# Expert-choice layer: biases outside the tiles, ranks by scans, and one buffer for all results

## What was changed

The bias b2 is no longer put into the output of every tile by a product of its own. At the end one product per 128 tokens multiplies the kept gates with a table of biases, and VectorE adds that to the kept sum of input and shared part.

The ranks are no longer worked out with tokens on the partitions. The transposed scores, which have one pair of an expert and a block of 128 tokens on each of 128 partitions, are compared with the threshold; scans along the rows count within a partition, and small bfloat16 products with 0 and 1 (or -1) tables count across partitions.

A list's places and its gates are made by two separate groups of products with a flag each. A tile is turned two tiles ahead of its product instead of one, with three copies kept instead of two, and rows are fetched six tiles ahead instead of four. The shared expert's products for three quarters of the tokens are spread over the 16 search steps, and those of the last quarter stand between the steps of the ranking and listing.

All results go into one buffer in DRAM, and each scatter waits for the one before it. The end loads that one buffer. The tables tri and ones are no longer loaded for this layer; the bias table grows to 128 x 16 x 128.

```diff
-FETCH_AHEAD = 4
+FETCH_AHEAD = 6
 GOT_RING = 8
+TILE_RING = 3
 HID_RING = 3
 RESULT_RING = 4
+SUMS = 1
...
-            ("bs2", [C, 1], F32), ("b2", [1, CH_EXPERTS, C], F32), ("sums", [P, 5, P], F32),
+            ("bs2", [C, 1], F32), ("b2", [P, TT, C], F32), ("sums", [P, 7, P], BF16),
...
             sp.wait_ge(zeroed, 1)
-            for n in range(2):
+            for n in range(SUMS):
                 sp.dma_start(sums_dram[n].rearrange("(p t) c -> p t c", p=P),
                              zero[:, :].unsqueeze(1).to_broadcast([P, TT + SPARE_ROWS // P, C])).then_inc(sums_zeroed, 16)
             sp.wait_ge(rows_kept, B)
             sp.dma_start(rows_dram.rearrange("(p t) c -> p t c", t=TT), rows[:, :, :]).then_inc(rows_stored, 16)
-            for n in range(2):
-                sp.wait_ge(scattered[n], 16 * ((CH_TILES + 1 - n) // 2))
+            sp.wait_ge(scattered[0], 16 * CH_TILES)
             for i in range(B):
-                for n in range(2):
+                for n in range(SUMS):
...
                 pool.wait_ge(result_ready, g + 1)
-                wait(pool, scattered[g % 2], 16 * (g // 2))
+                wait(pool, scattered[0], 16 * g)
                 nc.gpsimd.indirect_dma_start(
-                    out=sums_dram[g % 2], out_offset=bass.IndirectOffsetOnAxis(ap=put_at[:, g:g + 1], axis=0),
+                    out=sums_dram[0], out_offset=bass.IndirectOffsetOnAxis(ap=put_at[:, g:g + 1], axis=0),
                     in_=results[:, g % RESULT_RING, :], in_offset=None, compute_op=ALU.add) \
-                    .then_inc(scattered[g % 2], 16)
+                    .then_inc(scattered[0], 16)
...
             pool.wait_ge(rows_stored, 16)
-            pool.wait_ge(sums_zeroed, 32)
+            pool.wait_ge(sums_zeroed, 16 * SUMS)
...
-            def make_list(k):
+            def make_places(k):
                 wait(pe, chosen_ready, k + 1)
+                wait(pe, places_listed, k)
+                for j in range(LIST_TILES):
+                    last = nc.tensor.matmul(list_ps[:, j, :], chosen[:, k % 2, j * P:(j + 1) * P], ranks[:, :],
+                                            start=True, stop=True)
+                last.then_inc(list_ps_ready, 1)
+
+            def make_gates(k):
                 wait(pe, gates_listed, k)
                 for j in range(LIST_TILES):
-                    mine = chosen[:, k % 2, j * P:(j + 1) * P]
-                    nc.tensor.matmul(list_ps[:, j, :], mine, ranks[:, :], start=True, stop=True)
-                    last = nc.tensor.matmul(gates_ps[:, j, :], mine, gatesT[:, :], start=True, stop=True)
-                last.then_inc(list_ps_ready, 1)
+                    last = nc.tensor.matmul(gates_ps[:, j, :], chosen[:, k % 2, j * P:(j + 1) * P], gatesT[:, :],
+                                            start=True, stop=True)
+                last.then_inc(gates_ps_ready, 1)
...
-                nc.tensor.matmul(up_ps[g % 2][:, :], tileT[:, g % 2, :],
+                nc.tensor.matmul(up_ps[g % 2][:, :], tileT[:, g % TILE_RING, :],
...
             def down(g):
                 e = expert_of(g)
                 wait(pe, result_ready, g)
-                nc.tensor.matmul(out_ps, ones[0:1, :], b2[:, bass.ds(e, 1), :], start=True, stop=False)
                 for m in range(HT):
                     wait(pe, gelu_ready, HT * g + m + 1)
                     last = nc.tensor.matmul(out_ps, hid[:, g % HID_RING, m * P:(m + 1) * P],
-                                            w2[:, bass.ds(e, 1), m, :], start=False, stop=(m == HT - 1))
+                                            w2[:, bass.ds(e, 1), m, :], start=(m == 0), stop=(m == HT - 1))
                 last.then_inc(down_ready, 1)
...
+            def shared_product(n):
+
+                if n < HT:
+                    shared_up(0, n)
+                elif n < HT * (2 * SEARCHED - 1):
+                    i, half = divmod(n - HT, 2 * HT)
+                    if half % 2 == 0:
+                        shared_up(i + 1, half // 2)
+                    else:
+                        shared_down(i, half // 2)
+                else:
+                    shared_down(SEARCHED - 1, n - HT * (2 * SEARCHED - 1))
+
+            SEARCHED = B - 1
+            PRODUCTS = 2 * HT * SEARCHED
+            for s in range(SEARCH_STEPS):
+                count_all(s)
+                for n in range(PRODUCTS * s // SEARCH_STEPS, PRODUCTS * (s + 1) // SEARCH_STEPS):
+                    shared_product(n)
+                if s == 1:
+                    wait(pe, scores_ready, 1)
+                    nc.tensor.transpose(gatesT_ps, by_expert[:, :, :], core.ident[:, :]).then_inc(scores_turned, 1)
+                if s == 2 or s == 3:
+                    turn_rows(s)
+            wait(pe, w_loaded, W_LOADED)
+            wait(pe, ties_counted, 1)
+            for n in range(2):
+                last = nc.tensor.matmul(limit_ps, sums[:, n, :], counts[:, n:n + 1], start=(n == 0), stop=(n == 1))
+            last.then_inc(ties_summed, 1)
+            shared_up(B - 1, 0)
+            wait(pe, counted, 1)
+            wait(pe, scores_kept, 1)
+            nc.tensor.matmul(count_ps, sums[:, 2, :], counts[:, 2:3], start=True, stop=True).then_inc(summed, 1)
+            wait(pe, tiles_ready, 1)
+            for n in range(2):
+                nc.tensor.matmul(bounds_ps[:, n:n + 1], sums[:, 3 + n, :], counts[:, 2:3], start=True, stop=False)
+                last = nc.tensor.matmul(bounds_ps[:, n:n + 1], sums[:, 5 + n, :], tiles[:, :], start=False, stop=True)
+            last.then_inc(bounds_ready, 1)
+            shared_up(B - 1, 1)
+            shared_up(B - 1, 2)
+            wait(pe, rows_kept, B)
+            make_places(0)
+            make_gates(0)
+            shared_up(B - 1, 3)
             shared_down(B - 1, 0)
-            wait(pe, equal_ready, 1)
-            wait(pe, scores_kept, 1)
-            for n, weights in enumerate((tri, ones)):
-                last = nc.tensor.matmul(places_ps[:, n, :, :], weights[:, :], equal[:, :, :], start=True, stop=True)
-            last.then_inc(places_ready, 1)
+            make_places(1)
             for m in range(1, HT):
                 shared_down(B - 1, m)
-            wait(pe, w_loaded, W_LOADED)
-            wait(pe, mask_ready, 1)
-            nc.tensor.matmul(ranks_ps, mask[:, :, :], tri[:, :], start=True, stop=True).then_inc(ranks_ready, 1)
-            wait(pe, rows_kept, B)
-            wait(pe, counted, 1)
-            nc.tensor.matmul(count_ps, sums[:, 0, :], own_count[:, :], start=True, stop=True).then_inc(summed, 1)
-            wait(pe, tiles_ready, 1)
-            for n in range(2):
-                nc.tensor.matmul(bounds_ps[:, n:n + 1], sums[:, 1 + n, :], own_count[:, :], start=True, stop=False)
-                last = nc.tensor.matmul(bounds_ps[:, n:n + 1], sums[:, 3 + n, :], tiles[:, :], start=False, stop=True)
-            last.then_inc(bounds_ready, 1)
-            make_list(0)
-            make_list(1)
             wait(pe, shared_gelu_ready, HT * B)
+            turn(0)
+            turn(1)
+            make_gates(1)
             wait(pe, y_copied, B)
-            turn(0)
             for g in range(CH_TILES + 2):
                 if g < CH_TILES:
                     up(g)
                 if g >= 2:
                     down(g - 2)
-                if g + 1 < CH_TILES:
-                    turn(g + 1)
+                if g + 2 < CH_TILES:
+                    turn(g + 2)
                 if g % LIST_TILES == 0 and g // LIST_TILES + 2 < LISTS:
-                    make_list(g // LIST_TILES + 2)
+                    make_places(g // LIST_TILES + 2)
+                    make_gates(g // LIST_TILES + 2)
                 if g < CH_TILES:
                     turn_hidden(g)
+            wait(pe, kept_gates_ready, 1)
+            wait(pe, gates_listed, LISTS)
+            wait(pe, result_ready, CH_TILES)
             for i in range(B):
-                pe.wait_ge(mixed, i + 1)
+                for t in range(CT):
+                    last = nc.tensor.matmul(bias_ps[i][:, t * P:(t + 1) * P], b2[:, i * CT + t, :], kept_gates[:, :],
+                                            start=True, stop=True)
+                last.then_inc(bias_ready, 1)
+            for i in range(B):
+                pe.wait_ge(sums_loaded[i], 16)
                 for t in range(CT):
                     last = nc.tensor.transpose(mix_ps[i][:, t * P:(t + 1) * P], y[:, 0, i * CT + t, :], core.ident[:, :])
                 last.then_inc(mixed_turned, 1)
...
-                    act.wait_ge(scattered[g % 2], 16 * ((g - RESULT_RING) // 2 + 1))
+                    act.wait_ge(scattered[0], 16 * (g - RESULT_RING + 1))
...
-            nc.vector.tensor_scalar(above[:, :, :].rearrange("p t e -> p (t e)"), flat, least, None, ALU.is_gt, ALU.add,
-                                    accum_out=count[:, 0:1]).then_inc(count_ready, 1)
```

(161 more changed lines are left out.)

## The computation

```python
logits = xf @ gate_weight.T                       # xf: 2048 x 128, 8 experts
scores = softmax(logits, axis=-1).T
k = S * CAPACITY                                  # 2048 * 2
vals, idx = top_k(scores.reshape(-1), k)
eidx, tidx = idx // S, idx % S
gate = zeros((Ee, S)).at[eidx, tidx].add(vals)
h = gelu(einsum('sd,edf->esf', xf, W1) + b1[:, None, :], approximate=True)
y = einsum('esf,efd->esd', h, W2) + b2[:, None, :]
out = einsum('es,esd->sd', gate, y)
shared = gelu(xf @ Ws1 + bs1, approximate=True) @ Ws2 + bs2
out = out + shared
```

## Where the time went without the edit

| | |
|---|---|
| time, median of 3 runs (lowest to highest) | 1720.62 us (1720.16 to 1721.89) |
| the profiled execution's own time | 1727.94 us |
| its span in the profile | 1726.1 us |
| PE busy | 1531.5 us (89%) |
| DVE busy | 1038.2 us (60%) |
| ACT busy | 902.2 us (52%) |
| POOL busy | 495.8 us (29%) |
| mean granted TensorE clock | 0.94 |

### Profiler output for the unedited kernel

The page is one execution under the profiler, slowest core; times in us unless marked ns, Lnnn a source line. Parts: engine busy times, 40 slices in busy tenths (PEclk is TensorE's granted clock), DMA queues, the critical chain, the costliest instruction groups (busy, mean ns, idle before and its releaser), DMA issues. The chain is left out here.

```text
span 1726.1 us, 23897 instructions
## 1 busy us (share of the span) xinstructions
PE 1531.5 (89%) x7824; PEld 701.5 (41%) x7824; DVE 1038.2 (60%) x2468; ACT 902.2 (52%) x1642; POOL 495.8 (29%) x430
## 2 busy tenths in 40 slices
PE   7999999899988988779899985969789999879995
PEld 3444444344333333234343432468322221446663
DVE  6676774111138899957677748523488893565542
ACT  6766666425568887530266741012248886413443
POOL 5111100000148989600022210133012110026671
PEclk9999999999989999999999998969889997889997
DMA  5212110200000000010111074130412110602233
GB/s 155 56 32 55 57 30 2 94 0 1 2 3 5 1 5 5 1 46 0 25 29 39 10 299 149 10 24 9 151 52 75 61 44 1 207 8 32 36 38 82
DMA packets 64225, 83.40 MB, mean 48 GB/s; under 512 B 12459, under 2 KB 55137, under 8 KB 62216
## 3 DMA queue, kind: packets, MB, share of 16 engines
q1 hardware_dynamic: 55960, 75.03, 14.1%
q0 software_dynamic: 8144, 6.85, 3.4%
HBM read 53.28 MB, written 24.08 MB: 45 GB/s over the span
## 5 line engine op out<-in xcount | busy, mean ns | idle before, releaser
L696 ACT ACTIVATE a_probs_sb<-a_t_ps 128x512 f32<-128x512 f32 x512 | 286.7, 597 | 117.3 <-PE a_t_ps L545 70.6
L797 DVE CUSTOM_DVE_ANT_0 a_biased<-a_s_ps,a_bias 128x512 f32<-128x512 f32 x256 | 166.5, 686 | 66.5 <-issue 66.4
L541 PE MATMUL a_t_ps<-a_stack 126*128 126x512 bf16 (+1 forms) x512 | 163.1, 393 | 13.5 <-ACT a_probs_sb L696 4.7
L804 DVE TENSOR_REDUCE a_least_sb<-a_s_ps 128x2 f32<-128x1024 f32 x128 | 153.1, 1221 | 24.5 <-PE a_s_ps L522 23.7
L1595 POOL TENSOR_TENSOR s_dbu<-s_du,s_bs 128x1024 f32<-128x1024 f32 x64 | 152.3, 2389 | 33.2 <-DVE s_h L1675 27.2
L522 PE MATMUL a_s_ps<-a_stack 96*128 96x512 bf16 (+1 forms) x512 | 149.5, 396 | 10.5 <-DMA a_stack<-a_stacks 6.9
L1675 DVE TENSOR_TENSOR_SCAN s_h<-s_ps,s_dbu 128x1024 f32<-128x1024 f32 x64 | 146.6, 2290 | 13.9 <-ACT s_ps L1458 8.7
L559 PE MATMUL a_o_ps<-a_probs_sb,a_vpad 128*16 128x512 f32 x1024 | 140.0, 620 | 0.1
L1208 PE MATMUL s_ps<-s_hc,ident 128*128 128x512 f32 x256 | 122.2, 599 | 1.3 <-DVE s_hc L1684 1.3
L2092 ACT ACTIVATE q_probs_sb<-q_s_ps,q_most_sb 128x512 f32<-128x512 f32 x128 | 86.6, 683 | 46.4 <-DVE q_most_sb L2170 45.6
L1458 ACT ACTIVATE s_ps<-s_delta,s_decay 128x1022 f32<-128x1022 f32 x64 | 71.4, 1115 | 52.3 <-DVE s_h L1675 51.8
(11 more groups left out here) (527 smaller groups left out, 2861.9 us busy)
## 6 DMA issues: line engine op xcount, KB each, us to landing
x_wu<-in_x_wu SPq DMA_DIRECT2D x2, 4096.0 KB, 16.8
a_stacks<-a_p SPq DMA_DIRECT2D x16, 384.0 KB, 3.3
a_stack<-a_stacks SPq DMA_DIRECT2D x32, 192.0 KB, 3.9
a_stack<-a_stacks SPq DMA_DIRECT2D x64, 96.0 KB, 2.3
a_stacks<-a_p SPq DMA_DIRECT2D x16, 256.0 KB, 2.5
q_q<-q_q SPq DMA_DIRECT2D x32, 128.0 KB, 2.3
x_wd<-in_x_wd SPq DMA_DIRECT2D x2, 2048.0 KB, 33.2
c_w<-in_c_w SPq DMA_DIRECT2D x2, 2048.0 KB
```

The costliest lines, as they stand in the source:

```text
L541: last = nc.tensor.matmul(out, operand(1, k, pair, e, TURNED_ROWS)[:, t * P:(t + 1) * P], operand(0, k, pair, e, TURNED_ROWS), start=True, ...
L696: nc.scalar.activation(probs[:, y % PROB_RING, e, :], bank("turned", y, e), ACT.Exp, scale=-1.0).then_inc(probs_ready, 1)
L797: nc.vector.tensor_tensor_reduce(out=biased[:, e, :], in0=s_ps[:, 2 * (x % 2) + e, :], in1=bias[:, h, at:at + N], scale=1.0, scalar=3.0e38 ...
L804: nc.vector.tensor_reduce(least[:, k % 2, both], s_ps[:, 2 * (x % 2):2 * (x % 2) + 2, :], axis=AX.X, op=ALU.min).then_inc(least_ready, 1)
```

## Measured

The edit cost 0.79% of the run time.

| | before | after |
|---|---|---|
| time, median | 1720.43 us (1717.06 to 1728.77) | 1733.14 us (1728.13 to 1752.84) |
| ratio to before, 95% interval | | 1.0079 (1.0056 to 1.0103) |
| profiled execution's own time | 1727.94 us | 1731.20 us |
| its span | 1726.1 us | 1729.4 us |
| PE busy | 1531.5 us | 1499.5 us |

The change makes the kernel slower by 0.8%, 13 us, where about 24 us less were forecast.

What follows compares the result with a forecast made beforehand. It took GpSimd's work and the wait for each scatter's landing, both 3.2 us, to bound the tiles. 10 + 10 - 2 + 4 = 22 us less, 24 with the full-clock start, gave 1696.5 us, between 1687 and 1709.

Steps and rivals of the forecast that it cites:

- The forecast interval of the scatters: In the last layer's tiles, the time between scatter starts falls only from 3.54 to about 3.28 us, 10 us less.
- the chain: In the tiles, with one buffer each scatter waits for the landing of the one before, taken as 3.2 us.
- The strongest way to the other side: In the tiles, scatters land only after 4.3 us beside fetches on the same queue: 1735 us; slower had chance 0.04.
- The ranking: From the search's threshold to the first tile's product, 24.5 us falls to 14.5 us, 10 us less.
- a tile loop that starts at full clock: At the start of the tiles, some more gain from full clock, taking the sum from 22 to 24 us less.
- GpSimd's own work: In the tiles, one fetch and one scatter need 3.2 us of GpSimd per tile.
- TensorE's work a little below: In the tiles, TensorE alone would reach about 3.15 us per tile.
- The end: From the last scatter's landing to the layer's end, four loads replace eight and buffer additions go: about 4 us less.
- The 2 us put back for the last tiles: The last three tiles lose their shorter spacing to the wait for landings; about 2 us come back.

## Review

### Why the prediction was wrong

The main cause of the slowdown is the one buffer for all results: each scatter waits until the one before it has landed, so only one is under way. That sets the interval of the 39 tiles to 4.27 us where it was 3.54 us, 38 x 0.73 = 27.7 us more. With two buffers put back and all other parts of the change kept, the interval is 3.07 us and the kernel is faster than the one before by 1.8% (1.0 to 2.6%) instead of slower by 0.8%; with one buffer as the only change to the kernel before, the interval is 4.14 us and the kernel is slower by 1.0% (0.5 to 1.5%).

**The forecast interval of the scatters, 3.28 us, is the step that failed.** The prediction saw the chain, but sized its term too small: it took one landing as 3.2 us, since the plain loads behind the last scatter start 3.2 us after it. That is right for the queue that issues those loads (3.18 us in the changed kernel too). But the next scatter is started by GpSimd, and GpSimd starts 3.9 to 4.0 us after the scatter before, even among the last scatters, with no fetch left and no other work: 0.7 us later than the loads. With fetches between the scatters the median interval is 4.15 us, and four intervals of 5.0 to 5.8 us, with late landings, help to bring the mean to 4.27 us. From the first to the last scatter the prediction had 8 us less (10 us less, 2 us of them back), and 27.7 us more came: about 36 us, nearly the whole miss of 37 us.

The late landings show another price of the chain: each of the four delays everything behind it, by about 0.8 to 1.6 us. With two buffers GpSimd's longest wait for a landing in the tiles is 0.3 us, no more than the gap between any two of its records. Whether late landings also widen the spread of the times is not shown. The changed kernel's times spread over 25 us where those of the kernel before spread over 12 us, but beside the experiments the kernel before spread over 19 us and the kernel with two buffers over 18 us.

On the time of one such DMA the Trainium skill, "DMA: Bandwidth & Descriptors", section "Anatomy of one DMA — SWDGE (gpsimd) path", says that a DMA issued by GpSimd has a fixed cost of about 2.0 us, most of it the receipt of the write. The changed kernel's trace has this figure between two of its own: the loads behind the last scatter start 3.18 us after the start of GpSimd's record, which takes 1.55 us, so 1.63 us after its end; no run here separates the receipt from the rest. The same page, section "Two DMAs through the same engine are not ordered", says that only a wait on the first DMA's semaphore orders a second one that depends on it. The code has this wait for every pair of scatters into one buffer; no run here leaves it out.

**The strongest way to the other side was named, with too small a chance.** A landing of 4.3 us and 1735 us were written down; 4.27 us and 1733 us came, and being slower had been given a chance of 4%. The reason given for it, fetches on the same queue, was wrong: with 31 of the 39 fetches left out the interval is still 4.12 us. So it is partly luck that its number came so near.

**The ranking, 10 us less, was right in size.** From the comparison with the threshold to the first tile's product it is 14.9 us instead of 24.5 us: 9.6 us less. No run takes the parts of this gain one by one. The 2 us expected from a tile loop that starts at full clock came in the main: from the first tile's product to the first scatter the mean granted clock is 1.00 instead of 0.85, that product takes 1.12 us instead of 1.92 us, and the scatter follows 1.4 us sooner.

**GpSimd's own work was right as well.** The prediction put a fetch and a scatter at 3.2 us a tile, and TensorE's work a little below. With two buffers put back GpSimd starts a scatter every 3.19 us without a wait. What TensorE alone would take is not shown; it is busy for 108.5 of the 116.6 us there. Taking more from TensorE would be worth nothing then, since GpSimd is the limit; with the chain TensorE merely waits longer, 33.7 us for fetched rows, because GpSimd issues the fetches between the scatters.

**The end was right in its part and wrong in its tail.** From the last scatter to the last addition it is 11.0 us instead of 15.3 us, the 4 us forecast. The 2 us put back for the last tiles were counted twice, as the mean of 3.54 us already holds their two short intervals of 2.2 us. And the tail is longer than the prediction had it: ScalarE's last result is written 12.0 us before the last scatter starts, because up to four results stand in the chain. This is the same mis-sized landing once more, and it is part of the 27.7 us. That the layernorm behind the layer took 2.6 us less, at a higher granted clock, no term had forecast.

The forecast of about 24 us less would have fitted the change without its one buffer: with two put back the kernel takes 1693.6 us, beside 1726.0 us for the kernel before, which by the ratio is 17 to 45 us less.

What stays open: what GpSimd does in the 0.6 to 0.7 us between the landing, as the other engines see it, and the start of its next scatter (0.30 us of it may be the gap that stands between its records even without a wait); and why some landings come 0.8 to 1.6 us late. No run here separates either.

### What to carry to other kernels

Before two alternating targets of dependent DMAs are merged into one, compare the interval of the stage with the whole distance from one such DMA's start to the next one's start on the same engine, waiting; here 3.9 to 4.2 us against a tile of 3.2 to 3.5 us. Take that distance from the engine that will wait, not from another that happens to wait for the same landing. A saving at the end of a stage, here 4 us once, must be set against a cost in each of its 38 intervals.

### What the runs showed of the hardware that was not expected

One landing reaches the engines' work at different times: counted from the scatter's start, the plain loads' queue starts at 3.18 us, ScalarE at 3.34 us, and GpSimd's next scatter at 3.9 to 4.0 us. On GpSimd the record of an indirect DMA of 128 rows of 512 bytes is long, 0.99 us for a fetch and 1.59 us for a scatter with addition, with 0.30 us between two records: in no run here does a pair of fetch and scatter follow faster than every 3.2 us.
